# An attention layer: where VectorE adds a step's exponentials to the sums

## The chip, the cores and the metric

The kernel runs on one core of a Trainium2 chip. What counts is the device time of one execution in microseconds (us). It took 3699.81 us, the median of 3 runs (3698.88 to 3701.3). Engines are named as in the profile: PE (TensorE, matmuls), PEld (its weight loads), DVE (VectorE), ACT (ScalarE), POOL (GpSimd), SP (SyncE, which here issues all DMAs).

## The reference

The input x has 8 images of 768 channels and 32 x 32 = 1024 positions. Each image is group-normalised, goes through one self-attention layer with 12 heads of width 64, and is added to the result:

```python
qkv = xs @ in_proj_w.T + in_proj_b          # xs: 1024 positions x 768, of the normalised x
scores = jnp.einsum('bhqd,bhkd->bhqk', q, k) / jnp.sqrt(64.)
attn = jax.nn.softmax(scores, axis=-1)      # exp(score - maximum), divided by its sum
out = jnp.einsum('bhqk,bhkd->bhqd', attn, v)
out = out @ out_proj_w.T + out_proj_b
return x + out                              # all float32
```

## The kernel before

**High and low parts.** Matmuls read a rounded type (fp32r), so many operands are held as a high part and the low part that is left over: ph and pl for the exponentials p, xh and xl for x, oh and ol for the attention output, and the weights. A projection multiplies high by high, high by low and low by high.

**The order of the work.** An image has 6 *pairs* of heads (n counts the pairs of all images, 48 in all; 96 heads). A head has 8 *steps*, t = 0 to 7, one for each tile of 128 keys; s counts the 768 steps of the whole kernel, and g = 0 to 15 the steps of a pair (first head 0 to 7, second head 8 to 15). All engines run the same loop over s, each with its program written out by hand, and meet in semaphores. In each step:

- PE makes the scores of the step in ps_s (L1004, L1006), 128 keys x 1024 queries.
- ACT takes their exponential into p, `p_f`, a slice of `work` with two buffers (L654), and copies it to ph (L658).
- DVE adds p to `sums` (L813; t = 0 has none, t = 1 adds the first two p). POOL makes pl = p - ph (L550). POOL's program waits for `p_hi` and for `p_sum`, that is for the addition of the same step.
- PE multiplies ph and pl of two steps earlier with v (L953, L956) into ps_o.
- PE runs half of a projection chain of 18 matmuls (`run_chain`, L893 for q, k and v, L911 for the output) in one of two banks ps_c. Which chain is in which of a pair's 8 slots (two steps each) is in a table `slots`; in the first image there are no output chains. ACT and DVE read a finished chain at the next even g: `read_chain` (L718, L724) and `read_q` (L709) on DVE.

**The maxima.** The softmax needs each query's maximum before the head starts. In steps 2 to 6 the maxima of the *next* head are made: for 8 tiles of 128 queries PE computes the scores against all keys into ps_m (L923, two matmuls each; `next_max` waits until `max_done` tells that the tile before has been read), and DVE reduces them (`maximum`, L740). `MAXES` gives step 2 one tile, steps 3, 4 and 5 two tiles each, and step 6 one. ps_m is a single buffer. PE issues the first pair of matmuls behind the scores, the second pair behind the values and a third of the half chain. At the end of step 6 PE transposes the 8 maxima (L934), DVE copies them (L744), and SP sends them by a small DMA (L330) into a row of `qb`, which the scores of the next head's step 0 wait for.

**What else is near.** DVE, in the steps around: the denominator of the head before (L798, L802) and its output (L833), statistics of the next image (L682), low parts of weights in the first 6 pairs (L736, in steps g = 3, 7, 11, 14), low parts of v (L730). In pair 5 of each image but the last, steps 2 to 7 start with a low part of the next image's normalised x (L702). POOL, in the first head of a pair: the normalisation of the last pair's output (L528, ahead of pl at g = 4 and 5) and its low part ol (L532, ahead of pl at g = 6 and 8), and copies of k (L521). SP runs its own list in order: the spill of oh and ol (L350) stands ahead of the first head's maxima DMA.

Of the kernel before, what the change touches and what calls it, by code (L numbers as in the profile page):

```python
# [19 lines left out]
def conv_attention_kernel(nc, x, w_all, b_qkv, b_out, group_mean, out):  # L20
# [91 lines left out]
    def unit_of(s):  # L112

        n, g = divmod(s, STEPS)
        return unit_no.get(UNIT_STEPS[g](n)) if g in UNIT_STEPS and n < PAIRS else None
# [5 lines left out]
    with ExitStack() as ctx:  # L121
# [3 lines left out]
        def ps(name, shape):  # L125
            return ctx.enter_context(nc.psum_tensor(name, shape, F32))
# [51 lines left out]
        ps_m = ps("ps_m", [P, S])  # L178
# [501 lines left out]
        def _(dve):  # L680
# [52 lines left out]
            def split_low(u):  # L733
                dve.wait_ge(w_hi_done, u + 1)
                high, low = [flat(t) for t in unit_tiles(u)]
                nc.vector.tensor_tensor(low, raw_unit(u), high.bitcast(F32), ALU.subtract).then_inc(w_lo_done, 1)  # L736

            def maximum(hd, m, bank):
                dve.wait_ge(max_ready, KT * hd + m + 1)
                nc.vector.tensor_reduce(nmx[:, hd % 2, m:m + 1], bank[:], AX_X, ALU.max, negate=True).then_inc(max_done, 1)  # L740
# [33 lines left out]
            for s in range(TILES + 3):  # L774
                n, g = divmod(s, STEPS)
                b, pair = divmod(n, PAIRS)
                hd, t = divmod(s, KT)
# [3 lines left out]
                for i in range(NH):  # L781
                    m, at = divmod(s - 1 - i, STEPS)
# [19 lines left out]
                    nc.vector.reciprocal(inv_row[:], den[:]).then_inc(inv_copied, 1)  # L802
                maxes = MAXES.get(t, ()) if hd + 1 < HEADS else ()
                if t != 2:
                    for m in maxes:
                        maximum(hd + 1, m, ps_m)
                if s < TILES and t:
                    dve.wait_ge(p_exp, s + 1)
# [5 lines left out]
                                            ALU.add).then_inc(p_sum, 1)  # L814
                if s < TILES and unit_of(s) is not None:
                    split_low(unit_of(s))
                if t == 2:
                    for m in maxes:
                        maximum(hd + 1, m, ps_m)
                if c and c[0] == "qk":  # L820
                    read_q(c)
                if hd and t == 0:
# [273 lines left out]
```

## Time and profile before

| | us |
|---|---|
| median of 3 runs | 3699.81 |
| profiled execution | 3697.62 |
| its span | 3695.6 |
| PE busy | 3538.8 |
| DVE busy | 2972.7 |
| ACT busy | 2376.9 |
| POOL busy | 2361.0 |
| maxima, L740, 764 from ps_m, busy | 932.8 |
| additions, L813, 576 of them, busy | 889.6 |
| pl, L550, 768, busy | 1872.9 |

The profile comes from one execution; its span is that of the profiled instructions. Times in the timeline are from the start of the span. In a timeline row the first number is the start, the second the duration, and the brackets tell how long the engine was idle before and what ended that. The granted TensorE clock is 0.992 in the mean. A DVE instruction's span can begin a little before the one in front has ended.

### The profile page before, as it was taken

The numbers are of one execution on the slowest core, as the hardware profiler recorded it, in microseconds if no ns is written. First come the engines' busy times: TensorE is split into PE (matmuls) and PEld (weight loads), VectorE is DVE, ScalarE is ACT, GpSimd is POOL, SyncE is SP. The second block draws the span as 40 slices with busy tenths as digits, with TensorE's granted clock in tenths as the row PEclk, the third lists the DMA queues.
The fourth block names the chain that finished last, engine by engine and source line by source line (L and its number), as shares of the span: only waits on it lengthen the run. The fifth ranks groups of instructions, "written<-read, shape, count | busy, mean of one in ns | idle before, by whom it ended". The sixth has DMA issues, their size and how long they took to land.

```text
span 3695.6 us, 43699 instructions
## 1 busy us (share of the span) xinstructions
PE 3538.8 (96%) x15200; PEld 2771.4 (75%) x15200; DVE 2972.7 (80%) x2803; ACT 2376.9 (64%) x2614; POOL 2361.0 (64%) x1168
## 2 busy tenths in 40 slices
PE   7999899999999999999999999999999999999998
PEld 5666677777777777777777777777777777777776
DVE  6888888888788887888888887888888888887783
ACT  4767766667666666666666657666676666665662
POOL 2666666666666666666666666666666666666663
PEclk9999999999999999999999999999999999999998
DMA  3332333333323333233323433333333333322343
GB/s 104 102 96 88 107 129 106 124 105 123 123 97 135 117 134 100 100 129 116 130 92 109 138 115 120 106 105 133 115 124 105 106 134 114 121 91 95 116 157 121
DMA packets 187641, 423.15 MB, mean 115 GB/s; under 512 B 25760, under 2 KB 35872, under 8 KB 187424
## 3 DMA queue, kind: packets, MB, share of 16 engines
q1 hardware_dynamic: 187424, 420.38, 33.6%
q8 instruction: 122, 2.00, 0.2%
q14 instruction: 95, 0.78, 0.1%
HBM read 326.18 MB, written 93.72 MB: 114 GB/s over the span
## 4 chain that ended last, share of the span: by engine, by line
PE 68%; DVE 13%; ACT 11%; issue 6%; DMA 1%; POOL 0%; SPq 0%; ACTq 0%; POOLq 0%; DVEq 0%
PE ps_c L893 22%; PE ps_m L923 10%; PE ps_s L1004 7%; PE ps_s L1006 7%; PE ps_o L956 7%; PE ps_o L953 7%; PE ps_c L911 6%; ACT work L654 4%; DVE sums L813 4%; DVE nmx L740 3%; ACT work L665 2%; ACT ph L658 1%; ACT qa L597 1%; ACT ka L597 1%; DVE xl L702 1%
## 5 line engine op out<-in xcount | busy, mean ns | idle before, releaser
L550 POOL TENSOR_TENSOR pl<-work,ph 128x1024 fp32r<-128x1024 f32 x768 | 1872.9, 2439 | 1239.9 <-DVE sums L813 670.6
L654 ACT ACTIVATE work<-ps_s 128x1024 f32<-128x1024 f32 x768 | 788.6, 1027 | 826.5 <-PE ps_s L1006 818.7
L740 DVE TENSOR_REDUCE nmx<-ps_m 128x1 f32<-128x1024 f32 x764 | 932.8, 1221 | 321.6 <-PE ps_m L923 321.4
L813 DVE TENSOR_TENSOR sums<-sums,work 128x1024 f32<-128x1024 f32 x576 | 889.6, 1544 | 123.3 <-ACT work L654 122.9
L658 ACT ACTIVATE ph<-work 128x1024 fp32r<-128x1024 f32 x768 | 815.9, 1062 | 24.3
L923 PE MATMUL ps_m<-ka,qa 128*128 128x512 f32 x1528 | 507.4, 413 | 86.9 <-DVE nmx L740 48.5
L1004 PE MATMUL ps_s<-qa,ka 128*128 128x512 f32 x1536 | 508.0, 412 | 18.4 <-DMA qb<-max_row 17.1
L953 PE MATMUL ps_o<-ph,v 128*128 128x512 f32 x1536 | 485.2, 397 | 6.6 <-DVE work L833 4.9
L956 PE MATMUL ps_o<-pl,v 128*128 128x512 f32 x1536 | 482.3, 395 | 5.3 <-POOL pl L550 5.3
L1006 PE MATMUL ps_s<-qb,kb 65*128 65x512 f32 x1536 | 486.3, 398 | 0.0
L893 PE MATMUL ps_c<-xh,wqk_h 128*128 128x512 f32 x1152 | 454.3, 394 | 10.6 <-DVE xl L702 8.4
L893 PE MATMUL ps_c<-xl,wqk_h 128*128 128x512 f32 x1152 | 452.5, 393 | 0.0
L893 PE MATMUL ps_c<-xh,wqk_l 128*128 128x512 f32 x1152 | 451.9, 392 | 0.0
L923 PEld LDWEIGHTS ps_m<-ka,qa 128*128 128x128 f32 x1528 | 260.3, 189 | 240.2 <-DVE nmx L740 112.7
L953 PEld LDWEIGHTS ps_o<-ph,v 128*128 128x128 f32 x1536 | 291.5, 190 | 77.8 <-issue 8.1
L956 PEld LDWEIGHTS ps_o<-pl,v 128*128 128x128 f32 x1536 | 290.5, 189 | 74.3 <-POOL pl L550 6.8
L1006 PEld LDWEIGHTS ps_s<-qb,kb 65*128 65x128 f32 x1536 | 292.9, 191 | 66.4
L1004 PEld LDWEIGHTS ps_s<-qa,ka 128*128 128x128 f32 x1536 | 267.9, 190 | 99.4 <-issue 24.8
L893 PEld LDWEIGHTS ps_c<-xh,wqk_h 128*128 128x128 f32 x1152 | 218.2, 189 | 66.5 <-issue 9.5
L813 DVE TENSOR_TENSOR sums<-work 128x1024 f32<-128x1024 f32 x96 | 187.7, 1955 | 88.6 <-ACT work L654 88.6
L893 PEld LDWEIGHTS ps_c<-xh,wqk_l 128*128 128x128 f32 x1152 | 217.9, 189 | 46.9
L893 PEld LDWEIGHTS ps_c<-xl,wqk_h 128*128 128x128 f32 x1152 | 218.4, 190 | 45.5
(143 smaller groups left out, 4549.9 us busy)
## 6 DMA issues: line engine op xcount, KB each, us to landing
w_h<-wo_hi_scratch SPq DMA_DIRECT2D x86, 384.0 KB, 4.3
w_l<-wo_lo_scratch SPq DMA_DIRECT2D x86, 384.0 KB, 5.2
wqk_h<-w_hi_scratch SPq DMA_DIRECT2D x84, 384.0 KB, 4.1
wqk_l<-w_lo_scratch SPq DMA_DIRECT2D x84, 384.0 KB, 4.5
work<-inv_scratch SPq DMA_DIRECT2D x96, 256.0 KB, 3.6
o_scratch<-oh SPq DMA_DIRECT2D x94, 256.0 KB, 2.0
o_scratch<-ol SPq DMA_DIRECT2D x94, 256.0 KB, 2.3
work<-x_dram SPq DMA_DIRECT2D x90, 256.0 KB, 3.1
```

What stands on the lines that cost most here:

```text
L550: nc.gpsimd.tensor_tensor(pl[:, s % 2, :], p_f[:, s % 2, :], ph[:, s % PH, :].bitcast(F32), ALU.subtract).then_inc(p_lo, 1)
L654: nc.scalar.activation(p_f[:, s % 2, :], ps_s[:], ACT.Exp, scale=SCALE).then_inc(p_exp, 1)
L658: nc.scalar.activation(ph[:, s % PH, :], p_f[:, s % 2, :], ACT.Copy).then_inc(p_hi, 1)
L740: nc.vector.tensor_reduce(nmx[:, hd % 2, m:m + 1], bank[:], AX_X, ALU.max, negate=True).then_inc(max_done, 1)
L813: nc.vector.tensor_tensor(sums[:], p_f[:, (s - 1) % 2, :] if t == 1 else sums[:], p_f[:, s % 2, :], ALU.add).then_inc(p_sum, 1)
L893: last = nc.tensor.matmul(bank[:], ww[:, j, :], xx[:, j, half_of(i)], start=(j == 0 and k == 0), stop=(j == CT - 1 and k == 2))
L911: last = nc.tensor.matmul(bank[:], ww[:, j, :], oo[:, j, :], start=(j == 0 and k == 0), stop=(j == CT - 1 and k == 2))
L923: last = nc.tensor.matmul(bank[:, half_of(i)], qa[:, h, m * P:(m + 1) * P], ka[:, h, half_of(i)], start=True, stop=True)
L953: nc.tensor.matmul(ps_o[:, half_of(i)], v[:, n % 2, t, h, :], ph[:, u % PH, half_of(i)], start=(t == 0), stop=False)
L956: last = nc.tensor.matmul(ps_o[:, half_of(i)], v[:, n % 2, t, h, :], pl[:, u % 2, half_of(i)], start=False, stop=(t == KT - 1))
L1004: nc.tensor.matmul(ps_s[:, half_of(i)], ka[:, h, rows], qa[:, h, half_of(i)], start=True, stop=False)
L1006: last = nc.tensor.matmul(ps_s[:, half_of(i)], kb[0:D + 1, h, rows], qb[0:D + 1, h, half_of(i)], start=False, stop=True)
```

## The change

In steps with two maxima (t = 3, 4, 5) the addition of p to `sums` stands between the two, where it stood behind both. The split of the weights' low part, if the step has one, comes along and then stands in front of the second maximum, too. Steps 2 and 6 keep their order: in step 2 the one maximum stands behind the addition, in step 6 ahead of it.

```diff
@@ -802,7 +802,7 @@
                     nc.vector.reciprocal(inv_row[:], den[:]).then_inc(inv_copied, 1)
                 maxes = MAXES.get(t, ()) if hd + 1 < HEADS else ()
                 if t != 2:
-                    for m in maxes:
+                    for m in maxes[0:1]:
                         maximum(hd + 1, m, ps_m)
                 if s < TILES and t:
                     dve.wait_ge(p_exp, s + 1)
@@ -814,9 +814,8 @@
                                             ALU.add).then_inc(p_sum, 1)
                 if s < TILES and unit_of(s) is not None:
                     split_low(unit_of(s))
-                if t == 2:
-                    for m in maxes:
-                        maximum(hd + 1, m, ps_m)
+                for m in maxes if t == 2 else maxes[1:]:
+                    maximum(hd + 1, m, ps_m)
                 if c and c[0] == "qk":
                     read_q(c)
                 if hd and t == 0:
```

## Rows read from the trace of the kernel before

**Rows 1.** The page: busy time by engine; the chain that ended last, by line.

```profile
PE 3538.8 (96%) x15200; PEld 2771.4 (75%) x15200; DVE 2972.7 (80%) x2803; ACT 2376.9 (64%) x2614; POOL 2361.0 (64%) x1168
...
PE ps_c L893 22%; PE ps_m L923 10%; PE ps_s L1004 7%; PE ps_s L1006 7%; PE ps_o L956 7%; PE ps_o L953 7%; PE ps_c L911 6%; ACT work L654 4%; DVE sums L813 4%; DVE nmx L740 3%; ACT work L665 2%; ACT ph L658 1%; ACT qa L597 1%; ACT ka L597 1%; DVE xl L702 1%
```

**Rows 2.** Waits of the whole span: us in total, times, longest us.

```profile
POOL pl L550 <- DVE sums L813: 670.6, 322, 4.3
...
PEld ps_m L923 <- DVE nmx L740: 112.7, 158, 2.2
...
PE ps_m L923 <- DVE nmx L740: 48.5, 92, 1.8
...
PE ps_s L1004 <- DMA qb<-max_row: 17.1, 11, 4.5
```

**Rows 3.** Timeline of DVE, second head of pair n = 19, steps 3 and 4.

```profile
1530.45 1.23 DVE L740 TENSOR_REDUCE nmx<-ps_m 128x1 f32<-128x1024 f32 x1 [0.86 <-PE ps_m L923]
1531.59 1.22 DVE L813 TENSOR_TENSOR sums<-sums,work 128x1024 f32<-128x1024 f32 x1
1532.72 0.74 DVE L724 SCALAR_TENSOR_TENSOR work<-ps_c,bout,work 128x512 f32<-128x512 f32 x1
1533.38 1.22 DVE L740 TENSOR_REDUCE nmx<-ps_m 128x1 f32<-128x1024 f32 x1
```

**Rows 4.** Timeline of PE and of ACT, the same stretch.

```profile
1529.79 0.62 PE L923 MATMUL ps_m<-ka,qa 128*128 128x512 f32 x2
...
1532.55 0.63 PE L923 MATMUL ps_m<-ka,qa 128*128 128x512 f32 x2
...
1534.65 0.73 PE L923 MATMUL ps_m<-ka,qa 128*128 128x512 f32 x2
...
1532.75 1.03 ACT L654 ACTIVATE work<-ps_s 128x1024 f32<-128x1024 f32 x1 [3.24 <-PE ps_s L1006]
```

**Rows 5.** Timeline of DVE and of POOL, step 6 of that head.

```profile
1544.36 1.91 DVE L813 TENSOR_TENSOR sums<-sums,work 128x1024 f32<-128x1024 f32 x1
...
1542.79 2.40 POOL L550 TENSOR_TENSOR pl<-work,ph 128x1024 fp32r<-128x1024 f32 x1 [2.46 <-DVE sums L813]
```

**Rows 6.** Timeline of DVE, POOL and PE, first head of n = 19, steps 3 to 5.

```profile
1490.87 1.23 DVE L740 TENSOR_REDUCE nmx<-ps_m 128x1 f32<-128x1024 f32 x1 [0.27 <-PE ps_m L923]
...
1497.76 1.23 DVE L740 TENSOR_REDUCE nmx<-ps_m 128x1 f32<-128x1024 f32 x1 [0.86 <-PE ps_m L923]
...
1497.87 1.30 POOL L528 TENSOR_TENSOR work<-work 128x512 f32<-128x512 f32 x1
...
1499.86 0.63 PE L923 MATMUL ps_m<-ka,qa 128*128 128x512 f32 x2
```

**Rows 7.** Timeline of DVE and POOL, pair 5 of image 1 (n = 11), steps 4 and 5.

```profile
893.98 1.28 DVE L702 SCALAR_TENSOR_TENSOR xl<-xs,g_rstd,xh 128x1024 fp32r<-128x1024 f32 x1
...
895.84 1.21 DVE L740 TENSOR_REDUCE nmx<-ps_m 128x1 f32<-128x1024 f32 x1
...
901.35 1.22 DVE L740 TENSOR_REDUCE nmx<-ps_m 128x1 f32<-128x1024 f32 x1
...
894.29 3.20 POOL L550 TENSOR_TENSOR pl<-work,ph 128x1024 fp32r<-128x1024 f32 x1 [4.07 <-DVE sums L813]
```

**Rows 8.** Timeline of POOL, SP's queue and PE, steps 6 to 8 of that pair.

```profile
909.45 2.30 POOL L532 TENSOR_TENSOR ol<-work,oh 128x512 fp32r<-128x512 f32 x1
...
913.17 0.66 SPq L330 DMA_DIRECT2D qb<-max_row  x1
...
915.42 0.70 PE L1004 MATMUL ps_s<-qa,ka 128*128 128x512 f32 x2 [1.58 <-DMA qb<-max_row]
```

**Rows 9.** Timeline of DVE and PE, second head of n = 2, steps 4 and 5.

```profile
259.58 1.22 DVE L740 TENSOR_REDUCE nmx<-ps_m 128x1 f32<-128x1024 f32 x1
261.63 1.22 DVE L740 TENSOR_REDUCE nmx<-ps_m 128x1 f32<-128x1024 f32 x1 [0.83 <-PE ps_m L923]
...
263.90 1.22 DVE L740 TENSOR_REDUCE nmx<-ps_m 128x1 f32<-128x1024 f32 x1
...
262.91 0.73 PE L923 MATMUL ps_m<-ka,qa 128*128 128x512 f32 x2 [0.39 <-DVE nmx L740]
```

## The prediction

> **What bounds the kernel now.** The page comes first. PE is busy for 96% of the span, while DVE, the engine that is edited, is at 80% and POOL at 64% [rows 1]. The chain by line (second row) puts the score, value and projection matmuls ahead of everything; the two DVE lines of the change, the maximum L740 and the addition L813, hold 3% and 4% of it. So a reordering on DVE can only bring what PE waits for. The waits view lists that [rows 2]: the matmuls of the maxima wait for L740, 112.7 us before weight loads and 48.5 us before matmuls (these two overlap largely, they are not to be added); the scores wait 17.1 us, in 11 places, for the small DMA that brings the maxima into qb. POOL's 670.6 us behind the addition looks far larger, but no wait of PE on POOL comes near it: the values of a step are two steps behind its p, so an earlier pl is not waited for.
>
> Next, the timeline of one ordinary second head. A step with two maxima runs on DVE as first maximum (it ends at 1529.59), 0.86 us of waiting for the second matmul pair, second maximum (1530.45), addition (1531.59), then the next step's work [rows 3]. On PE the next step's first pair starts at 1532.55 [rows 4]; the second maximum ended at 1531.68. So there PE has 0.87 us of cover for a later second maximum. The second pair of step 4 (1534.65) takes 0.73 us instead of 0.62: it waits 0.11 us for the first maximum, which began at 1533.38 only because the addition and the projection's reading (L724) stood in front of it.
>
> **The ordinary step.** The edit adds and removes no instruction; in steps 3, 4 and 5 of each of the 95 heads that prepare another, 285 in all, it swaps a 1.22 us addition with a 1.23 us maximum. DVE instructions start about 0.08 us before the one in front ends. The addition now starts at 1529.51 (p of the step is ready by then: in step 4, exp on ScalarE ends at 1533.78 [rows 4], the first maximum at 1534.60) and ends at about 1530.73; the second maximum starts at 1530.65 in place of 1530.45, and ends 0.20 us later, of 0.87 us of cover. DVE is through with the step at 1531.87 in place of 1532.81, 0.9 us earlier. L724 then leaves the first maximum of step 4 free to start when its matmuls end, at about 1533.22, and the 0.11 us goes. This holds for the second heads of pairs 0 to 4 of images 1 to 7, which have a projection read in step 4: 35 x 0.11 = 3.9 us gained. Other ordinary steps show no wait there, so nothing is gained.
>
> **GpSimd and the addition.** An addition and a GpSimd tensor operation exclude each other [rows 5]: the addition that starts at 1544.36 ends at 1546.27, 1.08 us behind the end (1545.19) of a pl that had begun earlier. The maxima, which read PSUM, stay at 1.22 us throughout. The Trainium skill (SBUF — State Buffer, "Who interferes with whom") says the same of who blocks: of a DVE operation with two SBUF inputs and a GpSimd one that reads SBUF, the one issued second waits for the whole of the first, and a reduction never does; by it alone, pl would win every close race below, and the sum would be 0.75 us less per pair 5, 5 us less in all.
>
> The addition ends 2.1 us earlier (1530.73 for 1532.81), and pl can start that much earlier. In first heads POOL runs an o normalisation (L528, 1.30 us) right behind the pl of steps 3 and 4 [rows 6]. After the edit: the first maximum of step 3 (1490.87) ends at 1492.10, the addition at 1493.24, POOL's copy of k (0.6 us by the timeline) at 1493.8, pl at 1496.25, the normalisation at about 1497.5. The first maximum of step 4 ended at 1496.90, so the addition of step 4 is wanted at 1496.82; behind the normalisation it ends 1.08 us behind, at 1498.58; the second maximum runs 1498.50 to 1499.72 in place of 1497.76 to 1498.98. PE wants ps_m at 1499.86. The cover left is 0.1 us, and step 5 comes out the same way. I take nothing, the value nearest to the rows; below, the bound is a gain of nothing, above, 0.15 us in each of two steps of 47 first heads, 14 us.
>
> **Pair 5 of images 0 to 6.** There DVE also makes a low part of x (L702, two SBUF inputs) in front of each first maximum. The first maxima of steps 4 and 5 are 5.51 us apart (895.84, 901.35), more than PE needs, so DVE sets the pace [rows 7]. Before, L702 starts straight behind the addition (893.98) and pl (894.29) waits for it, for 3.20 us in place of 2.40. After, the second maximum stands between them, pl takes the port 0.13 us behind the addition, and L702 waits. Start to start: first maximum 1.14, addition 1.22, 0.13, pl 2.40, L702 1.08, less 0.08 for the overlap is 5.9 us: 0.4 us more per step, and with three such steps the first maximum of step 6 starts about 1.1 us late. Against this, the pl and ol are done earlier. Before, the low part ol of the last output waits for the addition of step 6 and ends at 911.75, SP spills it and only then issues the maxima's DMA (913.17), and scores start at 915.42 behind it [rows 8]. After, ol ends near 909.5, the addition of step 6 near 911.2, the DMA goes at 911.5 and, with the same 2.25 us, lands at 913.75. What is late next is the chain on PE, which needs the L702 of step 7. It starts within 0.1 us of pl. If DVE wins, the chain ends and scores start at 914.05, 1.4 us earlier; if POOL wins, L702 ends at 914.8 and scores start at 915.5, 0.1 us later. I take the middle, a gain of 0.65 us x 7 = 4.5 us, with 0.7 us lost and 9.6 us gained as ends.
>
> **The other DMA waits.** Of the 17.1 us, the longest one is 4.5 us [rows 2]: it is in the last pair, with no projection to hide it. The DMA there also stands behind a spill that waits for ol; ol gets ahead of the addition of step 6, the maxima are copied at about 3599.6, and the DMA goes some 2.1 us earlier. The small ones in other pairs give about 1 us. Together 3.1 us, between 0 and 5.
>
> **The first image.** Pairs 0 to 4 have no projection in steps 2 to 5 of their second head, and DVE sets the pace there [rows 9]: first maximum to first maximum is 4.32 us (259.58 to 263.90) of maximum, wait 0.83, maximum, addition. After, the wait is between second maximum and next first maximum (PE stands on ps_m there in either order), 1.14 + 1.14 + 1.22 + 0.8 = 4.3 us: no gain. But the next step's first matmul pair moves from 262.91 to about 263.1, and where the projection begins again, in step 6, this 0.2 us stays: 5 x 0.2 = 1.0 us lost. The weights' split, which now comes in front of the second maximum of step 3, changes nothing, since it stood in the same loop.
>
> **The sum.** -3.9 - 4.5 - 3.1 + 1.0 = -10.5 us against the profiled execution, 3697.6 us (span 3695.6, 2.0 around it). That is 3687.1 us. The median of the runs, 3699.8 us, is 2.2 us above the profiled one: 3689.3, rounded to 3689 us. About 0.2%, 7.4 us, is what a measurement can tell, so above 3692.4 it counts as no change.
>
> **Rivals.** *Nothing to be seen:* the 0.1 us of cover in first heads is about the rows' scatter; if it is short by 0.1 us in 2 x 47 steps, 9.4 us go against the 10.5 gained: 3698.7 us. For it: the cover is that thin; against it: maxima and additions vary by hardly 0.02 us. *Slower:* GpSimd's earlier work holds the addition, and with it the second maximum, longer than the cover. Place: steps 4 and 5 of first heads, and pair 5. Price: at 0.15 us 14 us, with POOL winning pair 5 (+0.7), less 3.9 and 3.1, plus 1.0 of the first image: +9 us, 3709 us. It decides from 0.135 us of stall a step (12.7 us over 94), that is once those second maxima come about 1.0 us later than before in place of my 0.74; for it, POOL's 1.30 us normalisation ahead of each of those additions; against it, the row order by which a DVE instruction that waits gets the port ahead of POOL's next. *More gained:* all of pair 5 goes DVE's way and the DMA waits go whole: -3.9 - 9.6 - 5 = -18.5, or with gains that I have not placed, 3677 to 3681 us. *Not as told:* another releaser than the addition holds the next first maximum; then rows 3 and 4 would stay as they are, in the first rival's time.
>
> **Chances.** Forecast 0.50 (its own range 3683 to 3695, so 0.42 faster and 0.08 same), no change 0.27, slower 0.13, more gained 0.10. Faster by over 0.2%: 0.52; within: 0.35; slower: 0.13. The range 3678 to 3703 leaves out most of the slower case and half of the larger gain.
>
> **What would show it.** In the trace after: L923 waits on L740 less, but only by some 5 to 10 us; in ordinary second heads the first maximum of step 4 waits for PE, and the pair behind it takes 0.62 us; the second maximum follows an addition with no idle time; the additions of step 6 in second heads fall from 1.9 to 1.22 us; in first heads additions of steps 4 and 5 take 1.7 to 1.8 us; in pair 5 L702 lasts about 2 us in steps 4 to 6, and the DMA goes ahead of 912. I am wrong if the first matmul pair of steps 4 to 6 shows waits in first heads throughout, or if scores of step 0 in pair 5 start later.

## The result and the profile after

The changed kernel took 3674.22 us, the median of 4 runs (3672.52 to 3679.67), beside 3699.35 us before (3697.13 to 3701.3). The ratio is 0.9935, its 95% interval 0.9923 to 0.9947: about 24 us faster, between 20 and 28. Run again later, beside its own runs of before, it came to 3677.48 and 3699.45 us, ratio 0.9938 (0.9924 to 0.9951). The prediction was 3689 us, with a range of 3678 to 3703: right in the direction, but less than half of the gain was seen, and the median of the first comparison lies below the range.

From the page of the kernel after: busy time by engine, and the groups of pl, of the maxima and of the additions (L-numbers behind L813 are one lower than before).

```profile
PE 3525.0 (96%) x15200; PEld 2769.2 (75%) x15200; DVE 2873.7 (78%) x2803; ACT 2374.6 (65%) x2614; POOL 2363.2 (64%) x1168
...
L550 POOL TENSOR_TENSOR pl<-work,ph 128x1024 fp32r<-128x1024 f32 x768 | 1853.6, 2414 | 1215.1 <-DVE sums L813 735.3
...
L740 DVE TENSOR_REDUCE nmx<-ps_m 128x1 f32<-128x1024 f32 x764 | 931.0, 1219 | 263.4 <-PE ps_m L922 263.4
L813 DVE TENSOR_TENSOR sums<-sums,work 128x1024 f32<-128x1024 f32 x576 | 768.9, 1335 | 132.6 <-ACT work L654 132.5
```

An addition takes 1335 ns in the mean, where it took 1544: 121 us less on DVE for the 576 of them. Alone an addition takes 1.22 us, so this is time in which it had stood beside a GpSimd operation and waited. DVE's share of the span fell by only 2 points, and PE, which bounds the kernel, stayed at 96%. The work on PE is the same; what went is its waiting, and some slow clock, told below.

The waits of the whole span, after: us in total, times, longest us.

```profile
POOL pl L550 <- DVE sums L813: 735.3, 433, 4.3
...
PEld ps_m L922 <- DVE nmx L740: 117.1, 152, 2.5
...
PE ps_m L922 <- DVE nmx L740: 57.1, 92, 2.0
...
PE ps_o L955 <- POOL pl L550: 6.6, 10, 2.0
PE ps_s L1003 <- DMA qb<-max_row: 6.3, 2, 4.8
```

Against [rows 2], PE's waits for the maxima have not fallen but risen a little (48.5 to 57.1 us, 112.7 to 117.1), and the scores' wait for the small DMA fell from 17.1 us in 11 places to 6.3 in 2. So the gain is not where the edit is. To find it I compared the two traces by the start of each step's first score matmul, 768 steps, and took the differences of their lengths. The spans differ by 22.7 us (3695.6 and 3672.9), and these are the places, for this one execution of each kernel:

| place | predicted, us | in the traces, us |
|---|---|---|
| step 4 of 35 ordinary second heads | -3.9 | -3.9 |
| pair 5: steps 4 to 8 of images 1 to 6, and all steps of image 0 | -4.5 | -12.4 |
| pair 4 of images 0 to 6, steps 8 to 10 | nothing | -5.3 |
| step 7 of first heads in pairs 0 and 1 | -1 | -2.1 |
| step 7 of the last pair | -2.1 | +0.4 |
| image 0, pairs 0 to 3 | +0.8 | +1.7 |
| the rest | 0 | -1.0 |

A second profiled execution of the changed kernel (`again` below) has a span of 3676.6 us. There the whole of pair 5 in images 0 to 6 is 8.1 us shorter than before, where it is 11.5 here; the difference is in images 3 to 6, where its clock fell in step 4. The other named places are within 0.5 us of the ones above. So the size of pair 5's part varies from execution to execution, that of the others hardly.

**The ordinary second head** of n = 19, steps 3 and 4, timeline of DVE and PE after:

```profile
1521.16 1.31 DVE L813 TENSOR_TENSOR sums<-sums,work 128x1024 f32<-128x1024 f32 x1
1522.39 1.21 DVE L740 TENSOR_REDUCE nmx<-ps_m 128x1 f32<-128x1024 f32 x1
1523.57 0.75 DVE L724 SCALAR_TENSOR_TENSOR work<-ps_c,bout,work 128x512 f32<-128x512 f32 x1
1524.90 1.22 DVE L740 TENSOR_REDUCE nmx<-ps_m 128x1 f32<-128x1024 f32 x1 [0.58 <-PE ps_m L922]
...
1526.33 0.63 PE L922 MATMUL ps_m<-ka,qa 128*128 128x512 f32 x2
```

The second maximum follows the addition with no idle time, DVE then waits 0.58 us for PE ahead of the next first maximum, where it was late before [rows 3], and the pair behind it takes 0.63 us in place of 0.73 [rows 4].

**Pair 5**, n = 11, the same stretch as [rows 7, 8]. Timeline of DVE, POOL, SP's queue and PE after:

```profile
891.08 2.66 DVE L702 SCALAR_TENSOR_TENSOR xl<-xs,g_rstd,xh 128x1024 fp32r<-128x1024 f32 x1
894.33 1.21 DVE L740 TENSOR_REDUCE nmx<-ps_m 128x1 f32<-128x1024 f32 x1
...
900.20 1.21 DVE L740 TENSOR_REDUCE nmx<-ps_m 128x1 f32<-128x1024 f32 x1
...
909.20 1.26 DVE L702 SCALAR_TENSOR_TENSOR xl<-xs,g_rstd,xh 128x1024 fp32r<-128x1024 f32 x1
910.40 1.21 DVE L813 TENSOR_TENSOR sums<-sums,work 128x1024 f32<-128x1024 f32 x1
...
890.26 2.40 POOL L550 TENSOR_TENSOR pl<-work,ph 128x1024 fp32r<-128x1024 f32 x1 [2.03 <-DVE sums L813]
...
905.03 2.29 POOL L532 TENSOR_TENSOR ol<-work,oh 128x512 fp32r<-128x512 f32 x1
...
909.30 0.66 SPq L330 DMA_DIRECT2D qb<-max_row  x1
...
908.03 0.71 PE L1003 MATMUL ps_s<-qa,ka 128*128 128x512 f32 x2
912.01 0.62 PE L1003 MATMUL ps_s<-qa,ka 128*128 128x512 f32 x2
```

pl starts at 890.26, so the low part of x that is due at 891.08 waits and takes 2.66 us in place of 1.28; the first maxima are 5.87 us apart (894.33, 900.20) in place of 5.51. That is the loss that the prediction worked out, 5.9 us for the step. But ol ends at 907.32, before the maxima of the step are ready, the DMA goes at 909.30, right behind the copied row, and step 7 lasts 3.98 us (908.03 to 912.01). Before, it lasted 6.32 us:

```profile
909.10 0.71 PE L1004 MATMUL ps_s<-qa,ka 128*128 128x512 f32 x2
```

(the row of before that goes with the one at 915.42 of [rows 8]).

**The clock.** Behind step 7 of pair 5 there is more. Stretches of 6 us that hold step 8 (columns: stretch, its length, busy time of PE, PEld, DVE, ACT, POOL with instructions, granted clock as a share, DMA share, GB/s), of the kernel before in pairs n = 17 and n = 11:

```profile
1364.00:1370.00 6.00, 5.86 (x19) 4.70 (x20) 4.76 (x5) 4.11 (x6) 5.00 (x3) 0.72 0.09 32
...
915.00:921.00 6.00, 5.58 (x24) 4.62 (x25) 5.03 (x5) 4.86 (x7) 4.78 (x4) 1.00 0.02 9
```

and of the kernel after in n = 17:

```profile
1358.00:1364.00 6.00, 5.66 (x25) 4.33 (x24) 3.89 (x4) 4.44 (x6) 6.00 (x4) 1.00 0.01 3
```

A mean of 0.72 over 6 us is 3.4 us at the lower of the two levels, 1.2 GHz in place of 2.4. PE had stood still for 1.6 us just before, for the maxima's DMA. In the profile of before this is seen in 4 of the 6 pairs 5 of images 1 to 6, and each of the four steps 8 is 1.6 us longer than the two others (5.56 and 3.97 us); after, it is seen in none. So steps 4 to 8 of pair 5 in images 1 to 6 divide into +0.9 us for steps 4 to 6, -2.3 for step 7, +0.55 for step 8 (below), six times, and -6.4 for the clock: -11.5 us, and with image 0, where the whole pair is 0.8 us shorter, -12.4. The clock also fell in other places after the change: in pair 5 of image 0 it was at 0.57 over 12 us around step 6, where it was at 0.86 before, and step 6 is 1.5 us longer; two more falls are in image 0, below. The mean over the whole span is 0.992 in both profiles, so the -6.4 us is what this place gained and not what the clock gave in all.

**Pair 4.** In step 8 of its pair (step 0 of the second head) DVE takes the group means of the next image. Timeline of DVE and POOL before:

```profile
1283.70 1.22 DVE L692 TENSOR_TENSOR g_diff<-mv,g_nmean 128x1 f32<-128x1 f32 x1
1284.95 1.22 DVE L694 SCALAR_TENSOR_TENSOR g_sq<-g_diff,mv 128x1 f32<-128x1 f32 x1
...
1282.49 2.41 POOL L550 TENSOR_TENSOR pl<-work,ph 128x1024 fp32r<-128x1024 f32 x1 [1.21 <-DVE sums L813]
1284.85 1.31 POOL L532 TENSOR_TENSOR ol<-work,oh 128x512 fp32r<-128x512 f32 x1
```

and after:

```profile
1280.13 1.26 DVE L692 TENSOR_TENSOR g_diff<-mv,g_nmean 128x1 f32<-128x1 f32 x1
1281.43 0.22 DVE L694 SCALAR_TENSOR_TENSOR g_sq<-g_diff,mv 128x1 f32<-128x1 f32 x1
...
1280.07 1.30 POOL L532 TENSOR_TENSOR ol<-work,oh 128x512 fp32r<-128x512 f32 x1
```

Two operations on one column each had taken 1.22 us apiece: g_diff ends when pl does (1284.92 and 1284.90), g_sq when ol does (1286.17 and 1286.16). After, pl of step 7 is over before g_diff starts, and only ol is left. DVE is 1.0 us ahead, and PE, which waits for the variance in step 10, 0.7 us. This carries GpSimd's earliness from step 6 over into the second head, which the prediction had not followed.

### The profile page after: what moved, and what is told of

Same layout as the page of the kernel before. It is cut to its first block, busy times and chain, and to the rows that moved or that the text cites. A ratio compares the mean times of both kernels' runs of the same rounds, so it can differ in the third digit from the quotient of the medians.

```text
span 3672.9 us, 43699 instructions
## 1 busy us (share of the span) xinstructions
PE 3525.0 (96%) x15200; PEld 2769.2 (75%) x15200; DVE 2873.7 (78%) x2803; ACT 2374.6 (65%) x2614; POOL 2363.2 (64%) x1168
## 4 chain that ended last, share of the span: by engine, by line
PE 68%; DVE 13%; ACT 11%; issue 6%; POOL 1%; DMA 0%; SPq 0%; ACTq 0%; DVEq 0%; POOLq 0%
PE ps_c L892 23%; PE ps_m L922 9%; PE ps_s L1003 7%; PE ps_o L955 7%; PE ps_s L1005 7%; PE ps_o L952 7%; PE ps_c L910 6%; ACT work L654 4%; DVE nmx L740 4%; DVE sums L813 4%; ACT work L665 2%; ACT ph L658 1%; ACT qa L597 1%; ACT ka L597 1%; PE ps_c L941 1%
## 5 line engine op out<-in xcount | busy, mean ns | idle before, releaser
L550 POOL TENSOR_TENSOR pl<-work,ph 128x1024 fp32r<-128x1024 f32 x768 | 1853.6, 2414 | 1215.1 <-DVE sums L813 735.3
L813 DVE TENSOR_TENSOR sums<-sums,work 128x1024 f32<-128x1024 f32 x576 | 768.9, 1335 | 132.6 <-ACT work L654 132.5
L922 PE MATMUL ps_m<-ka,qa 128*128 128x512 f32 x1528 | 505.8, 412 | 94.7 <-DVE nmx L740 57.1
L922 PEld LDWEIGHTS ps_m<-ka,qa 128*128 128x128 f32 x1528 | 259.7, 190 | 246.2 <-DVE nmx L740 117.1
L955 PEld LDWEIGHTS ps_o<-pl,v 128*128 128x128 f32 x1536 | 289.9, 189 | 78.1 <-POOL pl L550 11.3
L813 DVE TENSOR_TENSOR sums<-work 128x1024 f32<-128x1024 f32 x96 | 193.6, 2017 | 88.7 <-ACT work L654 88.7
L521 POOL CAST kb<-ka 64x512 fp32r<-64x512 f32 x192 | 239.2, 1246 | 27.6 <-ACT qa L597 15.4
```

The costliest lines, as they stand in the source:

```text
L521: nc.gpsimd.tensor_copy(kb[0:D, h, half_of(i)], ka[D:P, h, half_of(i)]).then_inc(k_dup, 1)
L550: nc.gpsimd.tensor_tensor(pl[:, s % 2, :], p_f[:, s % 2, :], ph[:, s % PH, :].bitcast(F32), ALU.subtract).then_inc(p_lo, 1)
L813: nc.vector.tensor_tensor(sums[:], p_f[:, (s - 1) % 2, :] if t == 1 else sums[:], p_f[:, s % 2, :], ALU.add).then_inc(p_sum, 1)
L922: last = nc.tensor.matmul(bank[:, half_of(i)], qa[:, h, m * P:(m + 1) * P], ka[:, h, half_of(i)], start=True, stop=True)
L955: last = nc.tensor.matmul(ps_o[:, half_of(i)], v[:, n % 2, t, h, :], pl[:, u % 2, half_of(i)], start=False, stop=(t == KT - 1))
```

## The experiments

Twelve kernels, each timed against the kernel before on the same chip, 5 to 11 runs of each. The medians of before were 3698.67, 3699.52 and 3699.45 us in the three groups of four. The verdicts below rest on the ratios and, for the places, on the profiled executions, compared step by step as above.

| kernel | median, us | ratio to before (95%) |
|---|---|---|
| p5_first | 3687.35 | 0.9972 (0.9961 to 0.9982) |
| p4_first | 3690.69 | 0.9981 (0.9972 to 0.9990) |
| second | 3695.30 | 0.9989 (0.9980 to 0.9998) |
| filler | 3691.78 | 0.9985 (0.9976 to 0.9993) |
| race_lost | 3679.55 | 0.9945 (0.9932 to 0.9957) |
| dma_first | 3687.56 | 0.9968 (0.9956 to 0.9981) |
| p5_step5 | 3679.77 | 0.9949 (0.9937 to 0.9962) |
| tsp | 3692.93 | 0.9984 (0.9975 to 0.9993) |
| again (the changed kernel) | 3677.48 | 0.9938 (0.9924 to 0.9951) |
| xl_early | 3675.99 | 0.9939 (0.9926 to 0.9951) |
| xl_tsp | 3676.57 | 0.9941 (0.9928 to 0.9953) |
| all_three | 3678.10 | 0.9942 (0.9930 to 0.9955) |

### Where the gain sits: the change in one place at a time

The three kernels make the number of maxima ahead of the addition depend on the pair or the head:

```diff
-                if t != 2:
-                    for m in maxes[0:1]:
-                        maximum(hd + 1, m, ps_m)
+                ahead = 0 if t == 2 else 1 if PLACE else len(maxes)
+                for m in maxes[:ahead]:
+                    maximum(hd + 1, m, ps_m)
...
-                for m in maxes if t == 2 else maxes[1:]:
+                for m in maxes[ahead:]:
                     maximum(hd + 1, m, ps_m)
```

PLACE is `pair == PAIRS - 1 and g < KT`, `pair == PARTS and g < KT` and `g >= KT`.

> The kernel before, with the addition between the two maxima only in the first head of pair 5 of each image (steps 3 to 5). Theory: most of the gain is made there, by GpSimd's pl and ol being done earlier in step 6, so that step 7 has no contended addition and low part of x, and the maxima's DMA leaves earlier. The two traces, compared step by step, put 11.5 us of the 22.7 into pair 5 of images 1 to 6 and its neighbours n = 5 and 47 with 1.7: this kernel is 10 to 14 us faster than before. Rival: the gain in pair 5 is carried over from earlier heads, or is scatter of the clock: under 5 us.

Measured: 11.3 us faster by the medians, 10.4 by the ratio. The theory holds: eight first heads of 96 heads bring nearly half of the gain. The spans of the two profiles differ by 11.2 us; 9.9 of it is in pair 5, and 1.4 ahead of the first step, where nothing was changed.

> The kernel before, with the new order only in the first head of pair 4. Theory: pl and ol end earlier in steps 6 and 7, and the two one-column operations of the group statistics on DVE (g_diff and g_sq, 1.22 us each before, held behind pl and ol) lose one of these waits: 0.7 us in each of 7 pairs, 5 us faster. Rival: that gain belongs to the second head of pair 4, whose step 10 it shows in: nothing here, within 1 us.

Measured: 8.0 us faster by the medians, 7.0 by the ratio and by the spans. In the trace, steps 8 to 10 of pair 4 are 0.7 us shorter in images 1 to 6, as expected, and 1.2 in the first; that is 5.4 us. The remaining 1.6 us come mostly from pair 5, where this execution had 2 falls of the clock behind step 7 in place of 4 (-3.2), less some that is longer elsewhere. The rival falls: the gain shows in the second head, but is made in the first.

> The kernel before, with the new order only in second heads. Theory (the prediction's first term): the output projection's reading and the first maximum of step 4 are no longer late, 0.11 us in each of 35 heads, 3.9 us, and nothing in the first image: 3 to 5 us faster. Rival: it gives nothing by itself, within 1 us, as PE makes the time up later.

Measured: 3.4 us by the medians, 4.1 by the ratio. The theory holds. (The profiled execution took 3698.65 us; its clock fell behind step 7 of pair 5 in images 0 to 5. Still, step 12 is 0.11 us shorter in 35 pairs, and that is the term.)

The three, with the 2.1 us of step 7 in pairs 0 and 1, add to 23.6 us by the ratios (10.4 + 7.0 + 4.1 + 2.1) and 24.8 by the medians (11.3 + 8.0 + 3.4 + 2.1); the whole change gives 22 to 25. Each of the three carries an interval of over 3 us to either side, so the sum shows no large interplay of the parts, and can't exclude one of a few us.

### What a fall of the clock costs

```diff
                 if s < TILES:
+                    if 0 < b < B - 1 and pair == PAIRS - 1 and g == 8:
+                        bank_free(c)
+                        for _ in range(6):
+                            nc.tensor.matmul(ps_c[bank_of[c]][:], qa[:, 1, 0:P], ka[:, 1, half_of(0)], start=True, stop=True)
                     wait(pe, p_exp, s)
```

> The kernel before, and in pair 5 of images 1 to 6 PE does 6 matmuls more, whose result is thrown away, in the time in which it waits for the maxima's DMA ahead of step 8 (6 x 0.23 = 1.4 us of a wait of 1.6 to 1.7). They take nothing from anybody. Theory: in the profile of before, the clock fell to its lower level for 3.4 us behind this wait in 4 of the 6 pairs, and each fall costs 1.6 us; with PE kept busy it does not fall: 4 to 8 us faster, 6.4 at the centre, and step 8 takes 4.0 us in all six. Rival: the clock falls for another reason: no gain, or 0 to 1 us slower.

Measured: 6.9 us faster by the medians, 5.5 by the ratio (2.6 to 8.9), with more work on PE and nothing else changed. In its profile, the stretch of n = 17 that was at 0.72 before:

```profile
1363.00:1369.00 6.00, 5.85 (x26) 4.54 (x25) 5.60 (x5) 4.72 (x6) 4.78 (x4) 1.00 0.04 16
```

All six steps 8 take 4.0 us, the four that had been long are each 1.6 us shorter, and step 7 is as long as before. So a wait of 1.6 us on PE can cost up to twice its length, and this is a real part of what the change removes. How often it does is chance in part: over images 1 to 6 the fall is there in 4 of 6 such waits in the profile of before, 5 of 6 in second, 5 of 6 in tsp, 2 of 6 in p4_first, and 0 of 3 in p5_step5. In the eight profiles in which this wait is gone (after, again, p5_first, dma_first, race_lost, xl_early, xl_tsp, all_three) step 8 has none in 48.

### The DMA's wait, and who gets the port

```diff
+                turn_max(2 * n + 1)
                 if n:
                     spill(n - 1, 0)
                 if b and tail:
                     store(1, outs[1])
-                turn_max(2 * n + 1)
```

> The kernel before, in its old order on DVE, with one edit on SP: the DMA of the first head's maxima is issued ahead of the spill of oh and ol. Theory: what pair 5 gained behind step 6 was only this DMA's wait (1.7 us) and the clock's fall behind it (1.6 us in two of three pairs), and nothing of it needs the additions' new place; the chain on PE and then the values' wait for pl come next, so 2 to 2.5 us in each of 7 pairs, 4 us in the last pair, 1 elsewhere: 17 to 23 us faster than before, with the waits of the scores on this DMA near 0. Rival: the port is the cause, and with the additions in their old place the low part of x of step 7 holds PE as long as the DMA did: under 7 us.

Measured: 12.0 us faster by the medians, 11.8 by the ratio, between the two expectations and outside both. Waits of its trace:

```profile
PEld ps_o L956 <- POOL pl L550: 9.0, 12, 2.3
PE ps_s L1004 <- DMA qb<-max_row: 4.7, 3, 2.7
PE ps_o L956 <- POOL pl L550: 4.1, 4, 1.8
```

The DMA's wait is gone but for 4.7 us. Step 7 of pair 5 is 1.75 us shorter in images 1 to 6 and 1.1 in image 0 (the changed kernel: 2.33), and the clock does not fall behind it. But step 8 is 0.8 us longer: its values wait for the pl that runs in step 7, which in the old order stands behind ol and then behind the low part of x. In the last pair step 7 is 1.8 us shorter and the steps behind it give this back. So the DMA is the wait that ended last in step 7, and most of pair 5's gain comes with removing it alone (9.8 of 11.5 us in the profiles, images 0 to 6); the remainder, 0.6 us in step 7 and the later steps, needs GpSimd to be early.

```diff
                 if t == 7 and hd + 1 < HEADS:
                     copy_maxima(hd + 1)
+                    if last and g == 7:
+                        nc.vector.tensor_copy(spare_row[:], ps_m[0:KT, 0:P])
```

> The changed kernel, and in step 7 of pair 5 (images 0 to 6) DVE copies the row of maxima a second time, into a tile that nobody reads, ahead of the low part of x (L702). The copy takes 0.27 us, and L702 starts 0.2 us later, behind the start of GpSimd's pl. Theory: L702 and pl start within 0.02 us of each other in the changed kernel, and DVE had the port; now POOL has it, L702 ends 2.2 us later, the projection on PE waits for it, scores of step 8 start 1.5 us later, and behind a wait of this size the clock falls in some of the pairs: 9 to 17 us slower than the changed kernel, that is 8 to 16 us faster than before. Rival: L702 of step 7 is not what sets step 8; the time stays the changed kernel's, 25 us under before.

Measured: 3679.55 us, 20.3 us under before by the ratio; the two intervals overlap with those of the changed kernel (0.9932 to 0.9957, and 0.9924 to 0.9951). The experiment did not do what it was made for. Timeline of DVE and POOL, step 7 of n = 17 (lines are up to 3 higher in this kernel):

```profile
1354.12 0.27 DVE L783 CAST spare_row<-ps_m 8x128 fp32r<-8x128 f32 x1
1354.31 1.26 DVE L703 SCALAR_TENSOR_TENSOR xl<-xs,g_rstd,xh 128x1024 fp32r<-128x1024 f32 x1
1355.51 1.20 DVE L816 TENSOR_TENSOR sums<-sums,work 128x1024 f32<-128x1024 f32 x1
...
1354.12 4.84 POOL L551 TENSOR_TENSOR pl<-work,ph 128x1024 fp32r<-128x1024 f32 x1 [1.89 <-DVE sums L816]
```

The low part of x starts 0.19 us behind pl and still takes 1.26 us; pl waits for it, and for the addition behind it, and takes 4.84 us. Step 7 keeps its length (within 0.01 us), step 8 is 0.2 us longer, in all of images 1 to 6. So in this place DVE has the port with 0.2 us to spare: it was no even race in the changed kernel. (In step 4, with 0.82 us between them, 890.26 and 891.08, POOL has it.) As a rule for other places this does not hold: p5_step5, next, has the opposite outcome with closer starts. What the time would be with POOL ahead in step 7 was not shown by this run; its profiled span, 3677.1 us, is that of `again`, 3676.6, within 0.5 us.

```diff
+                ahead = 0 if t == 2 else 1 if g >= KT or t == 5 or pair < PAIRS - 1 or b + 1 == B else len(maxes)
```

> The changed kernel with the old order in steps 3 and 4 of the first head of pair 5, images 0 to 6; step 5 has the new one. Theory: in steps 4 and 5 the low part of x again stands directly behind the addition and is not held by pl, 0.47 and 0.37 us less; step 5's new place is enough to have pl and ol done early in step 6; about 0.45 to 0.85 us in each of 7 pairs: 3 to 6 us faster than the changed kernel, 28 to 31 under before. Rival: GpSimd runs late through steps 4 and 5 in the old order, ol is late again, and the gain of pair 5 goes: 14 us under before.

Measured: 3679.77 us, 18.9 us under before by the ratio (14.1 to 23.3), which the changed kernel's 22.9 (18.1 to 28.1) overlaps; by the spans it is 8.5 and 4.8 us longer than the two profiles of the changed kernel. The theory falls: not faster. Steps 4 and 5 are 0.47 and 0.37 us shorter, as said, but steps 6 and 7 together 2.1 us longer in each of images 1 to 6. Timeline of DVE and POOL around step 6 of n = 17:

```profile
1348.28 2.28 DVE L813 TENSOR_TENSOR sums<-sums,work 128x1024 f32<-128x1024 f32 x1
1351.62 3.54 DVE L702 SCALAR_TENSOR_TENSOR xl<-xs,g_rstd,xh 128x1024 fp32r<-128x1024 f32 x1
...
1349.44 2.27 POOL L528 TENSOR_TENSOR work<-work 128x512 f32<-128x512 f32 x1
1351.66 2.40 POOL L550 TENSOR_TENSOR pl<-work,ph 128x1024 fp32r<-128x1024 f32 x1
```

In the old order GpSimd is late through step 4 and 5, the addition of step 5 waits for the pl of step 4, and the low part of x of step 6 then stands behind the normalisation and the pl: 3.54 us. This is so in images 2, 4 and 6 (and 0). In images 1, 3 and 5 the same three operations come due in the same order and at the same distances, and it goes the other way, here n = 11:

```profile
903.91 1.27 DVE L702 SCALAR_TENSOR_TENSOR xl<-xs,g_rstd,xh 128x1024 fp32r<-128x1024 f32 x1
...
903.96 3.50 POOL L550 TENSOR_TENSOR pl<-work,ph 128x1024 fp32r<-128x1024 f32 x1
```

The low part of x, 0.05 us ahead of pl by the recorded starts (0.04 in n = 17), has the port, step 6 takes 4.95 us in place of 6.66, and then it is ol that comes late: step 7 waits for the maxima's DMA again and takes 5.75 us in place of 3.98. Either way 2.1 us are lost. So the even race that the prediction had in mind exists, in this kernel and not in the changed one. The order in one step sets what the port is doing a step and a half later.

### Is it the port in pair 4?

```diff
-                nc.vector.tensor_tensor(g_diff[:], mv[:, 0:1], g_nmean[:], ALU.add).then_inc(gn_step, 1)
+                nc.vector.tensor_scalar(g_diff[:], mv[:, 0:1], g_nmean[:], None, ALU.add).then_inc(gn_step, 1)
...
-                nc.vector.scalar_tensor_tensor(g_sq[:], g_diff[:], g_diff[:], mv[:, 1:2], ALU.mult, ALU.add).then_inc(gn_step, 1)
+                nc.vector.tensor_scalar(g_sq[:], g_diff[:], g_diff[:], mv[:, 1:2], ALU.mult, ALU.add).then_inc(gn_step, 1)
```

> The kernel before, with the two one-column operations of the group statistics (g_diff and g_sq, each with two tensor inputs in SBUF, 1.22 us in pair 4) written with one tensor input and per-partition scalars. Theory: their 1.22 us were waits for GpSimd's pl and ol to give the port back; with one tensor input they don't wait and take 0.2 us; pair 4 gains what the changed kernel gained there or more, 0.7 to 1.3 us in each of 7 pairs: 5 to 9 us faster. Rival: the scalar operands go the same way and wait as well, or pair 4's gain had another cause: within 1.5 us.

Measured: 6.6 us faster by the medians, 5.9 by the ratio (2.6 to 9.2). Timeline of DVE and POOL, the same step 8 as above:

```profile
1281.76 0.21 DVE L692 TENSOR_SCALAR g_diff<-mv,g_nmean 128x1 f32<-128x1 f32 x1
1282.01 0.27 DVE L694 TENSOR_SCALAR g_sq<-g_diff,mv 128x1 f32<-128x1 f32 x1
...
1280.56 2.40 POOL L550 TENSOR_TENSOR pl<-work,ph 128x1024 fp32r<-128x1024 f32 x1 [1.21 <-DVE sums L813]
```

With one tensor input they take 0.21 and 0.27 us in the middle of pl, on the same data and in the same place. Steps 9 and 10 of pair 4 are shorter by the same 0.7 us as in the changed kernel, and no more, so that beyond 1 us on DVE something else is late on PE's way. The Trainium skill (SBUF — State Buffer, "Who interferes with whom") lets a DVE operation contend with GpSimd's reads when both its inputs are tensors in SBUF; the two forms side by side, 1.22 and 0.21 us on the same data, agree.

### On top of the changed kernel

`again` is the changed kernel; `xl_early` adds this to it, `xl_tsp` the edit of tsp too, and `all_three` that of dma_first too:

```diff
-                if last and 2 <= g < 2 + CT:
+                if last and g in (2, 3, 7):
                     normalise_lo(b + 1, g - 2)
...
+                if last and g in (3, 4, 5):
+                    normalise_lo(b + 1, g - 1)
                 for m in maxes if t == 2 else maxes[1:]:
                     maximum(hd + 1, m, ps_m)
```

> The changed kernel itself, for a closer interval and beside the three that follow. Expected: 22 to 26 us faster than before. The parts measured one by one (first heads of pair 5: 11, of pair 4: 7 or 8, second heads: 3 to 4, and 2 for the DMA waits in the other first heads) add to 23 to 25; a sum of parts that comes out under 20 or over 28 would mean that they are not independent.

> The changed kernel, and in pair 5 of images 0 to 6 the low parts of x (L702) of steps 4, 5 and 6 are made one step earlier, directly behind the addition and ahead of the second maximum. Theory: what pair 5 loses in the changed kernel (0.9 us over steps 4 to 6) is L702 held behind pl; directly behind the addition it has the port, pl waits for it, and step 6 still finds pl and ol early. First maximum to first maximum is then 5.5 us as in the kernel before: 0.8 to 0.9 us in each of 7 pairs, 4 to 8 us faster than the changed kernel, 29 to 33 under before. Rival: the second maximum, pushed back by 1.2 us, makes PE wait for ps_m by as much as is gained, or pl and ol fall late again and step 7 waits as in the kernel before: no faster than the changed kernel, or slower by up to 10.

> The one before this, and the two one-column group statistics (g_diff and g_sq) with one tensor input and scalars, so that they don't wait for GpSimd. In the kernel before that gave 6 us. Theory: the change has taken the larger part of these waits already, and PE reaches the point where the next thing is late (the same 0.7 us a pair): 0 to 2 us more. Rival: the two add up, 5 us more.

> The one before this, and the maxima's DMA of the first heads issued ahead of the spill. By itself, on the kernel before, it gave 12 us. Theory: the change has taken the waits on this DMA but for the last pair (5.0 us there); there 1.8 us go, and the later spill holds ScalarE's next high part of the output: within 2 us of the one before. Rival: it still adds several us in pair 5.

Measured: all four are 21 to 23 us faster than before, and none can be told from another. For again the theory holds. For xl_early it falls: in images 1 to 6 step 4 of pair 5 is 1.1 us shorter and step 8 0.6, but steps 6 and 7 are together 0.7 to 1.0 us longer, and in images 1 and 2 step 5 is 2.3 us longer, since the low part of x now comes due before ScalarE has made its high part, and then stands behind pl again; image 0 loses 2.7 us in step 6. Timeline of DVE and POOL of xl_early, n = 17, step 5:

```profile
1343.69 2.68 DVE L702 SCALAR_TENSOR_TENSOR xl<-xs,g_rstd,xh 128x1024 fp32r<-128x1024 f32 x1 [0.91 <-ACT xh L588]
...
1342.92 2.38 POOL L550 TENSOR_TENSOR pl<-work,ph 128x1024 fp32r<-128x1024 f32 x1 [1.26 <-DVE sums L813]
```

For xl_tsp and all_three the theory holds: what tsp and dma_first give on the kernel before, 6 and 12 us, the changed kernel already has, within the few us that can be told. In the last pair, step 7 of all_three is 3.0 us shorter than in xl_tsp, and the steps behind it are longer by most of that. No kernel here beats the changed one by more than can be measured.

## Why the prediction was right and wrong

- **The ordinary second head: right.** 35 times 0.11 us, 3.9 us; in the traces 3.9, and 3 to 4 us in a kernel of its own.
- **The cover of 0.1 us in first heads: right.** The additions of steps 4 and 5 take 1.70 us there (n = 19) behind the normalisation (1.76 was worked out), and in pairs 0 to 3 of images 1 to 7 steps 4 to 6 of the first heads are as long as before, within 0.2 us each in the sum over 28 pairs. The slower rival and the first rival fall with this.
- **Pair 5, the loss: right in kind.** 5.9 us from first maximum to first maximum was worked out, 5.87 were measured between steps 4 and 5; over steps 4 to 6 it is 0.9 us where 1.1 was said. Image 0 loses 2.5 us there, 1.5 of it in step 6 with the low clock.
- **Pair 5, the gain: this is the step that failed first.** "If DVE wins ... 1.4 us earlier; if POOL wins ... 0.1 us later. I take the middle". The 1.4 us were exact (in images 1 to 6 scores of step 8 come 1.40 us earlier relative to step 4, 1.42 in n = 11 relative to step 3), but there was no even race: DVE has the port in all six, and in race_lost with 0.19 us more, too. By the rule quoted in the prediction pl was to win every close race; it did not, with L702 0.01 us ahead of it by the recorded starts in the changed kernel and 0.19 us behind it in race_lost. In image 0 GpSimd is later, its pl has run for 1.2 us when L702 comes due, L702 takes 2.33 us, and steps 4 to 7 are 0.2 us longer. That mis-sized the term: 8.2 us in steps 4 to 7 of the seven pairs where 4.5 were said.
- **The clock: left out of the sum.** The row for this was at hand, a granted clock of 0.72 behind the very wait of [rows 8] in most images. Four falls of 1.6 us each are 6.4 us in the profiled pair of executions, and filler shows 5.5 us of it by the ratio and 6.9 by the medians. That there were four and not two or six is chance. In the other direction, step 8 is 0.55 us longer in images 1 to 6, since the pl that runs in step 7 gives way to DVE twice (4.64 us by the trace in place of 2.4) and the values wait for it; that was not in the sum either.
- **Pair 4: left out.** The prediction followed GpSimd's earliness to step 6 and stopped there. It goes on to step 8, where two small operations stand behind pl and ol: 0.7 us six times and 1.2 in image 0, 5.3 us. p4_first and tsp show the place and the mechanism. The rows stood in the timeline of before as two one-column operations of 1.22 us. It is 5.3 us in both profiles of the changed kernel, and so the surest of the parts that were left out.
- **The other DMA waits: half right.** The small ones give 2.1 us for 1 said; in the last pair 2.1 us were promised and none came: the longest wait on this DMA is 4.8 us after, 4.5 before [rows 2]. Step 7 of the last pair takes 6.4 to 7.6 us in all twelve profiles that issue this DMA behind the spill, of either order on DVE, so that nothing is left of the 2.1. The DMA did leave earlier (4.4 us behind the start of step 6's scores, in place of 7.3), but its landing was late. Timeline of SP's queue, before and then after:

```profile
3602.04 0.65 SPq L330 DMA_DIRECT2D qb<-max_row  x1
```

```profile
3577.16 0.80 SPq L330 DMA_DIRECT2D qb<-max_row  x1
```

  Before, the scores that wait for it start at 3604.3, 2.3 us behind the issue; after, at 3582.57, 5.4 us behind it. Large loads for the last pair had been put into the queues just then, and the DMA engines are busy at 0.97 of their time over the 2.3 us behind the issue and at 0.60 over the next 3.0, then idle (before: at 0.72 over the 2.3 us to the start of the scores); that the loads delay it was not tested. In all_three and in dma_first, which issue it ahead of the spill, step 7 of that pair is 3.0 us shorter than in xl_tsp and 1.8 than before, and the next steps give it back.
- **Image 0: about right.** 1.0 us lost was said for its five pairs, 0.8 of it in pairs 0 to 3; these lose 1.7, of which about 1.5 are two falls of the clock in step 12 that this execution had and the one before had not. They seem to belong to the change: all eight profiles with the new order in second heads have one or both of them, and none of the six with the old order there. Why was not tested.
- **What would show it: two signs of it were wrong.** PE's waits for the maxima were to fall by 5 to 10 us and rose by 9, as pair 5's loss is in them and its gain is not. L702 was to last 2 us in steps 4 to 6 and lasts 2.6.

The chances gave the larger gain 0.10, with the thought that "all of pair 5 goes DVE's way and the DMA waits go whole": -18.5 us. Its first half is what happened, in six pairs of seven; the long DMA wait of the last pair stayed; and pair 4 and the clock came on top, so that 3674.22 us lies below even the 3677 to 3681 of that rival.

## What to carry to other kernels

An edit that makes an engine *early* has to be followed for as long as its earliness lasts, to every place where something stands behind it, and not only over the steps that are edited: here steps 7 to 10 of the pairs, where no line was changed, became 31 us shorter in sum, and the edited steps 3 to 5 of the first heads nearly 9 us longer. Where two engines share a port, look in the timeline for small operations with a long duration; a one-column operation of 1.2 us was a wait here, not work. And price a wait on PE by the granted clock of the stretch behind it, too: 1.6 us of standing still cost up to 1.6 us more, and how often it does takes more than one profile to tell.

## What the runs showed of the hardware

- Behind the same 1.6 us of waiting on PE, the clock fell to its lower level in 4 of 6 images in the profile of the kernel before, in 2 of 6 in p4_first, in 5 of 6 in second and in tsp, and in 0 of 3 in p5_step5. Six matmuls put into the wait kept it up in all six. The kernel before scatters over 3695.3 to 3704.3 us in 29 runs on one chip, and the time goes with the mean granted clock: the four fastest (up to 3695.7) have 0.992, the four slowest (from 3702.0) 0.987 to 0.989. Which falls these are, single runs do not show.
- When GpSimd's pl and a two-input DVE operation come close together, the recorded starts do not tell who has the port. DVE had it with a start 0.19 us behind pl's (race_lost: pl then took 4.84 us, through two DVE operations), and waited with one 0.82 us behind (the changed kernel), 0.77 us behind (xl_early), but also 0.02 us behind (the kernel before, an addition of 3.46 us in n = 1):

```profile
199.85 3.46 DVE L813 TENSOR_TENSOR sums<-sums,work 128x1024 f32<-128x1024 f32 x1
...
199.83 2.41 POOL L550 TENSOR_TENSOR pl<-work,ph 128x1024 fp32r<-128x1024 f32 x1 [2.18 <-PE ps_o L956]
```

  And in p5_step5 the same starts, within 0.03 us, went one way in three images and the other way in four. What decides was not found.
- A GpSimd operation that waits can be passed by two DVE operations in a row: pl in step 7 of pair 5 took 4.64 us (after, n = 11), behind the low part of x and then the addition. That is why the values of step 8 wait for it.
